# The front of a Mamba and expert-layer kernel, as eight overlapped items instead of four passes of two

**Profiler page.** The page is one execution under the profiler, slowest core; times in us unless marked ns, Lnnn a source line. Parts: engine busy times, 40 slices in busy tenths (PEclk is TensorE's granted clock), DMA queues, the critical chain, the costliest instruction groups (busy, mean ns, idle before and its releaser), DMA issues. The chain is left out here.

```text
span 2463.1 us, 52382 instructions
## 1 busy us (share of the span) xinstructions
PE 2165.1 (88%) x16672; PEld 1292.0 (52%) x16672; DVE 2088.7 (85%) x2997; ACT 1557.6 (63%) x2746; POOL 1206.6 (49%) x570
## 2 busy tenths in 40 slices
PE   4452899999999999999999993799899999999987
PEld 2221233333333333333333332788899989988886
DVE  7575799999999999999999993777877787777776
ACT  4553898888888888888888880334343434434332
POOL 3324356656566565665656652444444444454442
PEclk7675799999999999999999996899999999999998
DMA  4677221212212122122221214000100020000000
GB/s 119 188 215 215 54 45 39 42 41 44 45 38 42 42 43 45 37 42 43 42 45 37 42 34 142 1 1 0 35 1 0 0 69 1 0 1 1 9 9 17
DMA packets 355467, 114.88 MB, mean 47 GB/s; under 512 B 283001, under 2 KB 346113, under 8 KB 355137
## 3 DMA queue, kind: packets, MB, share of 16 engines
q1 hardware_dynamic: 350640, 110.79, 18.5%
q10 hardware_dynamic: 4752, 3.15, 0.4%
HBM read 67.98 MB, written 45.88 MB: 46 GB/s over the span
## 5 line engine op out<-in xcount | busy, mean ns | idle before, releaser
L1352 DVE TENSOR_TENSOR_SCAN arena<-behind 128x1040 f32<-128x1040 f32 x512 | 1185.8, 2354 | 36.2 <-ACT behind L876 30.7
L931 ACT ACTIVATE arena<-PS,arena 128x512 f32<-128x512 f32 x512 | 348.4, 689 | 544.7 <-PE PS L1118 543.8
L866 ACT ACTIVATE behind<-PS 128x512 f32<-128x512 f32 x1024 | 557.3, 597 | 135.2 <-DVE arena L1352 117.6
L876 ACT ACTIVATE behind<-PS 128x512 f32<-128x512 f32 x1024 | 585.7, 638 | 1.9 <-PE PS L1023 1.9
L1039 PE MATMUL PS<-arena 128*32 128x128 f32 x8192 | 565.6, 406 | 4.0 <-DVE arena L1352 3.9
L1130 PE MATMUL PS<-arena 128*128 128x128 f32 x4096 | 484.1, 278 | 23.7 <-DVE arena L1502 23.7
L1130 PEld LDWEIGHTS PS<-arena 128*128 128x128 f32 x4096 | 480.8, 195 | 34.8 <-DVE arena L1502 22.7
L1023 PE MATMUL PS<-arena 96*128 96x512 bf16 x1024 | 389.5, 392 | 53.5 <-ACT behind L876 3.6
L1118 PE MATMUL PS<-parts_xh,parts_w 128*128 128x512 f32 x1536 | 390.0, 407 | 25.3 <-DVE parts_w L1378 14.9
L1012 PE MATMUL PS<-arena,Ast 96*128 96x512 bf16 x1024 | 322.9, 389 | 35.6 <-DMA arena<-dl_d 33.0
L676 POOL COPY behind<-carry 128x64 f32<-128x64 f32 x128 | 262.9, 2055 | 184.5 <-DVE arena L1352 163.2
(11 more groups left out here) (116 smaller groups left out, 1437.9 us busy)
## 6 DMA issues: line engine op xcount, KB each, us to landing
dl_d<-arena SPq DMA_DIRECT2D x48, 256.0 KB, 3.3
du_d<-arena SPq DMA_DIRECT2D x48, 256.0 KB, 3.5
arena<-dl_d SPq DMA_DIRECT2D x512, 24.0 KB
arena<-b_d SPq DMA_DIRECT2D x64, 192.0 KB
arena<-du_d SPq DMA_DIRECT2D x512, 24.0 KB
b_d<-arena SPq DMA_DIRECT2D x48, 128.0 KB, 2.1
u_d<-arena SPq DMA_DIRECT2D x8, 512.0 KB, 5.1
sz_d<-arena SPq DMA_DIRECT2D x8, 512.0 KB, 5.6
```

The source lines that it names most:

```text
L866: nc.scalar.activation(seg(dA[:, half])[:, j * GI:(j + 1) * GI, 1:], PS[:, j, :].rearrange("p (i t) -> p i t", t=TC), ACT.Exp).then_inc(ex ...
L876: nc.scalar.activation(seg(dB[:, G_])[:, :, 1 + OCT * oct_:1 + OCT * (oct_ + 1)], PS[:, 2 + oct_ % 2, :].rearrange("p (t d) -> p d t", d=G ...
L931: nc.scalar.activation(hT[:, e % 2, c], PS[:, HIDDEN[(GT * e + c) % 3], :], ACT.Gelu, bias=bias1[:, lp, e * GT + c:e * GT + c + 1]).then_i ...
L1352: nc.vector.tensor_tensor_scan(hb[kk][:, q * QD * SEG:(q + 1) * QD * SEG], dA[:, q % 2], dB[:, G_, lo:lo + QD * SEG], 0.0, ALU.mult, ALU.a ...
```

**Timings so far.**

| what | value |
|---|---|
| time, median of 3 | 2464.47 us (2464.11 to 2465.05) |
| the profiled execution | 2464.83 us, its span 2463.1 us |
| VectorE busy | 2088.7 us (85%) |
| TensorE busy | 2165.1 us (88%) |
| ScalarE busy | 1557.6 us (63%) |
| GpSimd busy | 1206.6 us (49%) |
| the 512 scans (L1352) | 1185.8 us busy, 36.2 us idle ahead of them |
| first and last scan start | 261.1 and 1484.5 us |

**Reference program.**

```python
xn = layernorm(x) * ln_w + ln_b
xi, z = jnp.split(xn @ W_in, 2, axis=-1)          # 256 channels each
u = silu(causal_conv(xi, conv_w, taps=4) + conv_b)
dt_r, Bm, Cm = split(u @ W_xproj, [8, 64, 64])
delta = softplus(dt_r @ W_dt + b_dt)
for t in range(1024):                               # the recurrence, 256 x 64 states
    h = h * exp(delta[t] * A) + (delta[t] * u[t]) * Bm[t]
    y[t] = h @ Cm[t]
out = x + ((y + u * D) * silu(z)) @ W_out
```

**Modification.** The front becomes a straight program over eight items, k = 0 to 7 (ITEMS = 8, LAST = 7), with buffers by k % 2. On each engine the steps of item k stand among the later steps of item k - 1 and the first steps of item k + 2. Memory is laid out anew by when a tile is free. The common end of the front goes: the recurrence's operand tiles are cleared one by one on GpSimd, the first block's arguments are loaded during item 4 and its products during item 7, and the rest of the last item (its parts and their stores) runs beside the first block.

VectorE:

```diff
-            with dve.Fori(0, BP) as bp:
-                for half in range(2):
-                    it = bp * 2 + half
...
-            dve.wait_ge(a_rest, 2 * NIT + 2)
-            dve.wait_ge(a_xn, 2 * NIT + 2)
-            dve.sem_inc(a_end, 1)
-
-            dve.wait_ge(a_end, 4)
-            for i in range(2):
-                dve.wait_ge(a_stored[i], A_STORES * BP + 16 * i)
-            for kk in range(NBLK):
-                nc.vector.memset(rhs_d[kk], 0.0).then_inc(cleared[kk], 1)
+            def steps(k):
+                bb = k % 2
+                dve.wait_ge(a_ln, k + 1)
+                dve.wait_ge(a_slip, k + 1)
+                nc.vector.tensor_tensor(lg[bb], lg[bb], slip[bb], ALU.subtract).then_inc(a_exact, 1)
+                dve.wait_ge(a_exact, k + 1)
+                dve.wait_ge(a_rl, k + 1)
+                nc.vector.tensor_tensor(dd[bb][:, 0], lg[bb], rl[bb], ALU.add).then_inc(a_delta, 1)
+                dve.wait_ge(a_delta, k + 1)
+                nc.vector.tensor_tensor(dd[bb][:, 1], dd[bb][:, 0], u_s[bb], ALU.mult).then_inc(a_du, 1)
+
+            def remainder(k):
+                bb = k % 2
+                dve.wait_ge(a_p0, k + 1)
+                nc.vector.tensor_tensor(rest[bb][:, 0], dd[bb][:, 0].rearrange("p h t -> p (h t)"),
+                                        part[bb][0][:, 0, :], ALU.subtract)
+                nc.vector.tensor_tensor(rest[bb][:, 1], PS[:, 4 * bb + 2:4 * bb + 4, :].rearrange("p k d -> p (k d)"),
+                                        part[bb][0][:, 1, :], ALU.subtract).then_inc(a_rest, 1)
...
+            for k in range(ITEMS):
+                bb = k % 2
+                convolve(k)
+                if k < ITEMS - 2:
+                    input_moments(k + 2)
+                if k > 0:
+                    steps(k - 1)
+                if k < ITEMS - 2:
+                    input_norm(k + 2)
+                if k > 0:
+                    remainder(k - 1)
+
+                dve.wait_ge(a_mag, 2 * k + 1)
...
+            steps(LAST)
+
+            dve.wait_ge(a_p2, LAST)
...
+                    if q == 0 and not held(blk):
+                        remainder(LAST)
```

SyncE, which issues the DMAs:

```diff
+            for k in range(ITEMS):
+                it, bb = k // 2, k % 2
+                if 1 <= k < ITEMS - 3:
+                    load_x(k + 3)
+                sp.wait_ge(a_sz, k + 1)
+                sp.wait_ge(a_u, k + 1)
+                for dram, s in ((u_d, u_s), (sz_d, sz_s)):
+                    sp.dma_start(dram[it, bb].rearrange("(h p) t -> p h t", p=P), s[bb]).then_inc(a_stored[bb], 16)
+                if k == 4:
+
+                    sp.wait_ge(clear_d[0], 1)
+                    for i in range(2):
+                        sp.wait_ge(a_rows[i], ROW_STORES)
+                    load_args(0, 0, 0)
+                if k == LAST:
+                    sp.wait_ge(clear_u[0], 1)
+                    load_products(0, 0, 0)
+                sp.wait_ge(a_bc, k + 1)
+                sp.dma_start(c_d[it, bb], bc_t[bb][0:N]).then_inc(c_stored[bb], 16)
+                if k == LAST:
+                    sp.wait_ge(clear_d[1], 1)
+                    load_args(0, 0, 1)
+                    sp.wait_ge(clear_u[1], 1)
+                    load_products(0, 0, 1)
+                    for i in range(2):
+                        sp.wait_ge(c_stored[i], 16)
                     load_c(0, 0)
-            sp.wait_ge(a_rows[1], ROW_STORES * BP + 16)
+                if k > 0:
+                    store_parts(k - 1)
+                sp.wait_ge(a_blo, k + 1)
+                for p in range(PAIRS):
+                    sp.dma_start(b_d[it, :, bb, p, :].rearrange("(k p) n -> p k n", p=P),
+                                 b_part[bb][W_PART[p]].rearrange("p k b n -> p k (b n)")).then_inc(a_rows[bb], 16)
+            store_parts(LAST)
+            for i in range(2):
+                sp.wait_ge(a_rows[i], ROW_STORES * NIT)
+                sp.wait_ge(a_stored[i], A_STORES * NIT)
+                sp.wait_ge(c_stored[i], 16 * NIT)
```

GpSimd:

```diff
+                if k == 1:
+
+                    pool.wait_ge(a_ast, 16)
+                    nc.gpsimd.memset(words(rhs_d[0]), 0.0).then_inc(clear_d[0], 1)
+                if k == LAST:
+                    pool.wait_ge(a_zp, ITEMS)
+                    pool.wait_ge(a_stored[0], A_STORES * NIT)
+                    nc.gpsimd.memset(words(rhs_u[0]), 0.0).then_inc(clear_u[0], 1)
+
+                    pool.wait_ge(a_conv, ITEMS)
+                    pool.wait_ge(a_stored[1], A_STORES * NIT)
+                    nc.gpsimd.memset(words(rhs_d[1]), 0.0).then_inc(clear_d[1], 1)
+
+                    pool.wait_ge(a_u, ITEMS)
+                    pool.wait_ge(a_delta, LAST)
+                    nc.gpsimd.memset(words(rhs_u[1]), 0.0).then_inc(clear_u[1], 1)
+                if k > 0:
+                    last_part(k - 1)
...
+                if not held(blk):
+                    last_part(LAST)
+                    pool.wait_ge(a_rows[0], ROW_STORES * NIT)
+                    nc.gpsimd.memset(cd, 0.0).then_inc(prepared, 1)
+                    pool.wait_ge(prepared, 2)
                 if kk == 0:
                     spread_c(c, pair)
```

ScalarE:

```diff
+            for k in range(ITEMS):
+                bb = k % 2
+                if k > 1:
+                    act.wait_ge(a_stored[bb], A_STORES * (k // 2))
+                act.wait_ge(a_zp, k + 1)
+                nc.scalar.activation(sz_s[bb], PS[:, 4 * bb + 2:4 * bb + 4, :], ACT.Silu).then_inc(a_sz, 1)
+                act.wait_ge(a_conv, k + 1)
...
+                if 0 < k < LAST:
+                    take_xi(k + 1)
+                if k > 0:
+                    first_part_delta(k - 1)
+                act.wait_ge(a_dtp, k + 1)
+                nc.scalar.activation(dtr_s[bb][N:N + R, :], PS[N:N + R, 4 * bb, :], ACT.Identity).then_inc(a_dtr, 1)
+                if k > 0:
+                    first_part_du(k - 1)
+
+                if k > 1:
+                    act.wait_ge(a_p2, k - 1)
+                act.wait_ge(a_v, k + 1)
...
+                if k > 0:
+                    second_part(k - 1)
+                act.wait_ge(a_onep, k + 1)
+                nc.scalar.activation(lg[bb], one_p[bb], ACT.Ln).then_inc(a_ln, 1)
+                if k < ITEMS - 2:
+                    take_xnT(k + 2)
```

TensorE:

```diff
+            def gate_of(k):
+                bb = k % 2
+                if k > 1:
+                    pe.wait_ge(a_rest, k - 1)
...
+            for k in range(ITEMS):
+                bb = k % 2
+
+                pe.wait_ge(a_u, k + 1)
...
+                last.then_inc(a_dtp, 1)
+                if k > 0:
+                    turn_du(k - 1)
+
+                pe.wait_ge(a_dtr, k + 1)
+                pe.wait_ge(a_sz, k + 1)
...
+                last.then_inc(a_btp, 1)
+                if k < LAST:
+                    gate_of(k + 1)
+                if k < ITEMS - 2:
+                    turn_x(k + 2)
+                    inner(k + 2)
```

More of the change, by code:

```diff
@@ L36 @@
 NIT = BP * (L // TT)
+ITEMS = 2 * NIT
 PARTS = 3
@@ L154, in build @@
         at_[0] = 0
+        bc_t = [take(TT) for _ in range(2)]
+        dtr_s = [take(TT) for _ in range(2)]
+        win_s = take(4 * P)
+        wx_s = take(HALVES, R + 2 * N)
+        wdt_s = take(DI)
+        assert at_[0] <= GD * SEG
+        at_[0] = GD * SEG
+        u_s = [take(HALVES, TT) for _ in range(2)]
+        b_rest = [take(4, N) for _ in range(2)]
+        assert at_[0] <= 2 * GD * SEG
+        space[0], limit[0] = arena, ARENA
+        dd, rest, slip, lg, sz_s, conv, part, b_part = ([None, None] for _ in range(8))
+        at_[0] = 0
+        dd[0] = take(2, HALVES, TT)
+        slip[1] = take(HALVES, TT)
+        lg[1] = take(HALVES, TT)
+        rl = [take(HALVES, TT) for _ in range(2)]
+        rest[0] = take(2, 2 * TT)
+        st_a = take(2, 4, 6)
+        mv_a = take(2, 4, 2)
+        rs_a = take(2, 4)
+        assert at_[0] <= HB
+        at_[0] = HB
         a_stage_s = take_bf16(HALVES, RW, 2 * N)
@@ L174, in build @@
[L174 to L183, removed]
+        assert at_[0] <= HB + RD
+        at_[0] = HB + RD
+        xt = [take(4, H) for _ in range(2)]
+        xn = [take(4, H) for _ in range(2)]
+        xnT = [take(TT) for _ in range(2)]
@@ L184, in build @@
+        sz_s[0] = take(HALVES, TT)
         assert at_[0] <= LOWER
         at_[0] = LOWER
[L187 to L190, removed]
+        part[1] = [take_bf16(2, 2 * TT) for _ in range(PARTS)]
+        rest[1] = take(2, 2 * TT)
+        dd[1] = take(2, HALVES, TT)
+        b_part[1] = [take_bf16(4, 2, N) for _ in range(PARTS)]
         assert at_[0] <= LOWER + HB
-        slip = take(2, HALVES, TT)
@@ L193, in build @@
-        lg = take(2, HALVES, TT)
-        rl = take(2, HALVES, TT)
-        dd = take(2, 2, HALVES, TT)
+        at_[0] = LOWER + HB
+        xi = [take(HALVES, KC - 1 + TT) for _ in range(2)]
+        sz_s[1] = take(HALVES, TT)
+        assert at_[0] <= LOWER + HB + RD
+        at_[0] = LOWER + HB + RD
```

(216 more changed lines are left out.)

309 lines of the change are left out of this document (60 added, 249 removed).

**Estimate beforehand.** The front's order, with no engine full ahead of nearly gapless scans, was taken as the bound. First scan 56 us earlier, 6 us given back: 2464.5 - 56 + 6 = 2414 us, range 2398 to 2438.

**Effect.** The kernel now needs 1.8% less time.

The changed kernel takes 2420.9 us (median of 4, 2417.0 to 2423.3) against 2464.4 us (2464.1 to 2465.1) for the kernel before: a ratio of 0.982, 95% interval 0.9808 to 0.9832, or 43.4 us less. The profiled execution took 2423.3 us, its span 2421.5 us.

A forecast was written before the change was run, and what follows sets the result against it.

The forecast's parts named there:

- The front's gain comes through to the end.: Front ahead of the nearly gapless scans: each microsecond by which the first scan comes earlier should leave the kernel's end.
- An item will take 22 us instead of 26.7.: Front, per item: VectorE's 18 us, some 2 us waiting for the transposed product and its copy, and some ScalarE imbalance.
- "mostly" the start of each pass: Old front: an item needs some 18 us of VectorE but takes 26.7, mostly from VectorE's 7.6 us wait for ScalarE's copy.
- projections wait for the remainders: Old front, start of each pass: projections wait for the remainders of the pass before, so VectorE waits 7.6 us.
- The last item's convolution starts near 170 us, the first scan 35 us later, near 205.: End of the front: 16 + 7 x 22 = 170 us, then 35 us of memsets, last part and loads; scan 56 us earlier.
- 6 us are given back in the first blocks.: First scan blocks: last item's 12 stores, clearing of the spread tile and third block's loads fall there, costing 6 us.
- The slower way: single items at 33 us, from ScalarE's table changes and hand-offs.: Front: hand-offs no longer hidden, a table change for each; scan at 282 us, kernel 2491 us; slower by over 0.2%: 0.04.

**Why the prediction was right, and where it missed.**

An item is 512 tokens of one sequence, and the scans are the recurrence behind the items. Some of an item's results are split into three bf16 parts: VectorE takes the first part away (the remainder), ScalarE makes the second part from the remainder, and GpSimd's last part is the remainder less the second.

**The main cause.** The kernel gained 43.4 us (2464.4 to 2420.9 us) because the first scan starts 48.4 us earlier, at 212.7 instead of 261.1 us, of which 7.5 us are lost again among the scans. Most of it comes from removing the common end of the front. With all items overlapped as in the change, but with all engines meeting at the end, then clearing and only then loading the first block, the kernel took 2448.5 us: overlapping the items is worth 16.0 us, and doing the first loads, the clearing and the last item's rest beside other work 27.6 us. Of the 16.0 us 7.7 are an earlier last remainder (214.8 instead of 222.5 us); 8.0 are the shorter way from there to the first scan, with one item's last part and 12 stores in it instead of two items' (30.6 instead of 38.6 us). The clearing itself lay beside that way in both: in the kernel before the first of GpSimd's tiles was clear near 237.5 us, but the loads came at 246.1, behind 24 stores that SyncE had issued until 245.7. So what the old end cost is last parts, stores, loads and evacuations in a row.

**"The front's gain comes through to the end."** Right. From the last scan's start to the end of the span there are 978.6 us before and 977.9 after.

**"An item will take 22 us instead of 26.7."** This is the step that missed: 23.9 us. The forecast summed VectorE's 18 us of work, 2 us of wait for the transposed product and 2 us of imbalance. The wait was there (1.8 us, in the last two items 4.1), but the work took not 18 us but 21.4: GpSimd's last part, a subtraction of 3.8 to 4.1 us, fell on the start of a convolution, and its first tap (two instructions, one for each half of the channels) lasted 3.8 to 4.1 us instead of 1.0. With that subtraction cut to 64 of its 2048 columns the tap took 1.01 us, an item 21.8 us on average and the kernel 2406.2 us. With GpSimd's subtraction started only behind the tap, the tap took 0.87 us, the six multiply-adds behind it 8.4 to 8.6 instead of 4.6, and the kernel 2428.3 us. The forecast's 22 would have been met without this collision.

In the kernel before VectorE had next to nothing to do while GpSimd made the last parts, so those rows do not show it. But one row near the start held a sign, a first tap of 2.32 us instead of 1 beside a GpSimd memset (VectorE's row, then GpSimd's):

```profile
21.64 2.32 DVE L1221 TENSOR_SCALAR arena<-arena,chan_s 128x512 f32<-128x512 f32 x2
21.45 1.83 POOL L637 MEMSET behind<- 128x2080 f32 x1
```

Nor does its reason for the old 26.7 us hold as put, that the difference is "mostly" the start of each pass. In the last three passes VectorE waited 23.9 us there, but also 10.7 us for the projection behind the convolution, 8.0 us for stores of the pass before and 6.1 us for the transposed product's copy: it is half. The path was longer than "projections wait for the remainders", too: the remainder of the first pass was done at 62.2 us, but ScalarE then made the second part and only then, from 64.1 us, the copy of the normalised input that the projection waited for; it began at 65.0 us.

**"The last item's convolution starts near 170 us, the first scan 35 us later, near 205."** It started at 178.3, all of the 8 us from the item's time (23.2 us on average over the seven items, since the first two are shorter); the scan followed after 34.4 us, at 212.7. The 35 us were right in size and only partly in path: products and evacuations did not follow GpSimd's work but ran beside it. The end is GpSimd's: ScalarE's eighth evacuation of products out of PSUM was done at 211.0, but GpSimd's small copy, which the scan also needs, came at 212.2, behind a memset that had waited 14 us for a store, a second memset and a last part.

**"6 us are given back in the first blocks."** 7.5 us, but mostly made of other things than the three named (the last item's stores, a clearing behind them, the third block's loads), so that the sizes are near each other is luck. The third block's loads cost nothing: 22 scans ran on from 238.45 without a gap. What cost was the last remainder between the first two scans (2.2 us), a late exponent (1.7), a scan held by GpSimd's last part (1.9) and the second block's start, held until the last item's stores had landed (1.75), the only one of the four that had been named.

**"The slower way: single items at 33 us, from ScalarE's table changes and hand-offs."** This did not happen; ScalarE was busy 15.6 us of an item's 24. The forecast missed the nearer way to end slower. With the loads of x moved behind the stores that wait for GpSimd, and nothing else changed, VectorE waited 11 us for x in each of four items, an item took 37 to 38 us, and the kernel took 2475.95 us, 0.42% more than before (interval 0.28 to 0.56%). So the gain also hangs on the place of the loads in SyncE's order: with them behind the stores all of it is lost.

The sum, 2464.5 - 56 + 6 = 2414 us, was 7 us under the measured 2420.9: 7.6 us from the first scan's start (48.4 us gained, not 56), 1.5 us from what was given back, less about 2 us that the median lies under the profiled run.

What stays open: four runs of the changed kernel spread over 6.3 us, and those of the kernel before beside them over 1 us. It is not the changed kernel alone: eight later runs of the kernel before spread over 7.3 us. Of the changed kernel's four, the two near 2423 us had a mean granted TensorE clock of 0.945 of full speed, the two at 2417.0 and 2418.9 us one of 0.948; what is cause and what effect, no run shows. That the second block waits for the last stores is inferred from the code and from SyncE's row; with GpSimd's subtraction cut, or started later, a row names the store itself.

**What to carry to other kernels.**

When a front feeds a long saturated stretch, look first at what stands between its last result and the first instruction of that stretch: a meeting of all engines, with the last item's rest ahead of the stores and the first loads behind them, cost 27.6 us here. Moving all that beside other work needed tiles laid out by when they are free, and their clearing ahead of time. When items are overlapped, ask for each piece of GpSimd work what VectorE does at that moment: the idle time of the old order may have hidden a collision, and moving the piece by a microsecond made it worse here (2420.9 to 2428.3 us). In an in-order DMA issuer, a load that feeds the next item belongs ahead of stores that wait for other engines.

**What the runs showed of the hardware.**

VectorE and GpSimd can hold each other up for nearly a whole instruction, and the held instruction is shown as busy, not idle. GpSimd's subtraction of 128x2048 elements, 3.8 to 4.1 us, held back a VectorE operation with a per-channel scalar (two in 3.8 to 4.1 us instead of 1.0), multiply-adds with two tensors in SBUF (six in 8.6 us instead of 4.6) and a scan (4.2 us instead of 2.3). The multiply-adds lost up to 4.0 us beside a subtraction of 4.07 us, so here the two engines did not share, one waited. GpSimd can be the loser too: its power of 128x4 elements took 1.92 us beside VectorE's additions in the changed kernel and 1.01 to 1.09 us in the kernel before, where VectorE made statistics and scaled tiles at that time. This is the exclusive lock that the Trainium skill describes in "SBUF — State Buffer", section "SBUF: two separate sides": an operation in a two-port mode or with two SBUF inputs and a GpSimd operation take the shared pair of ports for a whole instruction. By that rule all three forms can be held, the first one if it runs in a two-port mode, and the trace agrees in that all three were; no row shows the mode.

A memset on GpSimd did not hold scans back: from 225.47 us five scans took 11.23 us, 2.25 each, while GpSimd cleared a tile from 224.47 to 227.98 us. The same page limits the lock, for VectorE operations with two SBUF inputs, to GpSimd operations that read SBUF, and the trace agrees. A memset did hold a scaling with one tensor in SBUF: four that usually take 1.11 us took 2.75 us at 46.69 us, beside a memset that ended at 48.78.
